# Wider stationary reads in the S products of a two-layer spectral convolution

### What is the reference?

```python
def _L0_conv_ref(X, W_res, b_res, fw0, fw1):
    res = X @ W_res + b_res
    X_ft = jnp.fft.rfft2(jnp.transpose(X, (0, 3, 1, 2)), s=(r, r), norm='ortho')
    top = jnp.einsum('bixy,ioxy->boxy', X_ft[:, :, :modes, :modes], w0)
    bot = jnp.einsum('bixy,ioxy->boxy', X_ft[:, :, r - modes:, :modes], w1)
    ...
    return jax.nn.silu(Xo + res)
def _L1_conv_ref(x, conv, skip_kernel, skip_bias):
    ...
    return spectral + skip
# x is (8, 256, 256, 64)
x = x + _L0_conv_ref(_gn(x), ...)
x = x + _L1_conv_ref(_gn(x), ...)
```

### What was edited?

From the ninth group of a layer on, a product reads 128 consecutive columns from its channel's first column on as the stationary operand, instead of the channel's own 99 or 93, and writes 128 PSUM rows. The rows behind 99 or 93 hold values of the next channel, and no instruction reads them. The tile `rows` is 32 columns longer and these are set to zero once, so that the last channel has 128 columns to read. The first eight groups are as before, as are the moving operand, the order and all waits.

```diff
-        rows_room = keep("rows", [P, 3 * 33 * C], F16)
+        rows_room = keep("rows", [P, 3 * 33 * C + 32], F16)
...
                 def _(v):
+                    nc.vector.memset(rows_room[:, 3 * 33 * C:], 0.0)
                     nc.vector.memset(ones[:, :], 1.0).then_inc(s_one, 1)
...
             K3 = 3 * Q16.shape[3]
+            taken = K3 if n < S_EARLY else P
             for u in range(CH // width):
-                last = nc.tensor.matmul(bank[0:K3, width * u:width * u + width],
-                                        Q16[:, o0 + u].rearrange("p a k -> p (a k)"),
+                last = nc.tensor.matmul(bank[0:taken, width * u:width * u + width],
+                                        rows_room[0:96, K3 * (o0 + u):K3 * (o0 + u) + taken],
                                         D16[:, P * half + w0:P * half + w0 + width], start=True, stop=True)
```

### What did one profiled run look like?

The page is one execution under the profiler, slowest core; times in us unless marked ns, Lnnn a source line. Parts: engine busy times, 40 slices in busy tenths (PEclk is TensorE's granted clock), DMA queues, the critical chain, the costliest instruction groups (busy, mean ns, idle before and its releaser), DMA issues. The chain is left out here.

```text
span 360.5 us, 7572 instructions; the slowest of 8 cores (353.9 to 360.5 us)
## 1 busy us (share of the span) xinstructions
PE 280.0 (78%) x2932; PEld 176.3 (49%) x2932; DVE 238.2 (66%) x790; ACT 179.3 (50%) x315; POOL 88.8 (25%) x92
## 2 busy tenths in 40 slices
PE   0559945973974699999999999787958888779992
PEld 0112511441432499886877878345425644444541
DVE  0078759937501581387795899795949857877961
ACT  1012411343311966787865645633457567874552
POOL 0000000004000018876878888900201000000000
PEclk9998998796989759999999999956896598978998
DMA  7997999999899964696977894770700088435877
GB/s 201 306 330 249 282 333 333 349 342 335 292 310 326 333 279 155 194 290 240 285 252 235 249 264 135 241 217 4 242 3 0 2 252 333 204 151 232 337 312 291
DMA packets 14232, 87.56 MB, mean 243 GB/s; under 512 B 1812, under 2 KB 2420, under 8 KB 6772
## 3 DMA queue, kind: packets, MB, share of 16 engines
q1 hardware_dynamic: 14196, 87.08, 72.7%
HBM read 68.20 MB, written 18.87 MB: 242 GB/s over the span
## 5 line engine op out<-in xcount | busy, mean ns | idle before, releaser
L1106 POOL TENSOR_TENSOR tiles<-tiles,act_out 128x512 f32<-128x512 f32 x64 | 80.3, 1272 | 25.0 <-ACT act_out L1070 24.5
L997 PE MATMUL Rp<-Wskip,xts 128*128 128x128 f32 x512 | 71.6, 285 | 4.0 <-PEq L601 2.8
L997 PEld LDWEIGHTS Rp<-Wskip,xts 128*128 128x128 f32 x512 | 68.8, 199 | 8.7 <-issue 3.9
L225 DVE BATCH_NORM_STATS2 bst<-tiles 128x6 f32<-128x64 f32 (+1 forms) x352 | 57.3, 240 | 8.1 <-POOL tiles L1106 8.0
L225 DVE BATCH_NORM_STATS2 rows<-tiles 128x6 f32<-128x256 f32 x128 | 42.2, 408 | 27.0 <-DMA tiles<-in_x 26.9
L580 DVE TENSOR_TENSOR S<-Sp,Sh 99x512 f16<-99x512 f32 (+1 forms) x56 | 37.5, 673 | 29.6 <-ACT Sh L573 29.6
L178 PE MATMUL Yp<-tiles,tab 128*64 128x512 f32 x128 | 35.3, 702 | 27.4 <-DMA tiles<-in_x 14.3
L1070 ACT ACTIVATE act_out<-Rp,itau 128x512 f32<-128x512 f32 x64 | 43.7, 684 | 19.5 <-PE Rp L1009 18.5
L573 ACT ACTIVATE Sh<-Sp,tab 99x512 f16<-99x512 f32 (+1 forms) x56 | 38.2, 685 | 21.4 <-PE Sp L565 17.2
L593 DVE STREAM_TRANSPOSE tiles<-tiles 128x512 f32<-128x512 f32 x64 | 41.6, 682 | 0.0
L1214 PE MATMUL Rp<-tiles,Wskip 32*64 32x512 f32 x512 | 38.6, 716 | 1.9 <-PEq L601 1.9
(11 more groups left out here) (162 smaller groups left out, 285.6 us busy)
## 6 DMA issues: line engine op xcount, KB each, us to landing
tiles<-in_x SPq DMA_DIRECT2D x11, 2048.0 KB, 19.2
xts<-in_xt SPq DMA_DIRECT2D x32, 512.0 KB, 5.4
out<-xts SPq DMA_DIRECT2D x11, 1024.0 KB, 4.9
tiles<-in_fw SPq DMA_DIRECT2D x4, 2048.0 KB, 18.7
more_weights_ahead<-in_fw SPq DMA_DIRECT2D x3, 2048.0 KB, 34.1
S<-in_conv SPq DMA_DIRECT2D x6, 1024.0 KB, 8.6
out<-rows SPq DMA_DIRECT2D x5, 1024.0 KB, 4.9
xts<-in_fw SPq DMA_DIRECT2D x1, 2048.0 KB, 13.7
```

The lines of the kernel that those rows point to most:

```text
L225: return nc.vector.bn_stats(bst[:, st, g, :], tiles.rearrange("p t b (w c) -> p (t b w) c", c=C)[:, :, 2 * g:2 * g + 2])
L997: last = nc.tensor.matmul(Rp[ch % BR][:, P * i:P * i + P], xts[:, u % XT, P * wp:P * wp + P], Wskip[:, :], start=i == 0, stop=False)
L1106: nc.gpsimd.tensor_tensor(chunk(ch), chunk(ch), act_out[:, ch % AO, :], ALU.add).then_inc(x1_ready, 1)
```

### How fast was the old version?

| what | value |
|---|---|
| median of 3 runs | 362.25 us (361.67 to 363.35) |
| the profiled execution: its own time | 362.26 us |
| the profiled execution: span of the slowest core | 360.5 us |
| TensorE busy, matmuls (PE) | 280.0 us, 78% |
| TensorE busy, weight loads (PEld) | 176.3 us, 49% |
| VectorE busy | 238.2 us, 66% |
| ScalarE busy | 179.3 us, 50% |
| GpSimd busy | 88.8 us, 25% |
| S products (L565), PE, bank Sp | 320 records, 27.8 us, 229 ns each |
| S weight loads (L565), PEld, bank Sp | 320 records, 23.7 us, 142 ns each |
| height products of layer 1 (L1233), PE | 512 records, 24.4 us, 201 ns each |
| weight loads of L1233, PEld, 93x128 float16 | 512 records, 20.1 us, 103 ns each |

### Did it help?

Run time went down by 0.6%.

The changed kernel took a median of 361.91 us in 20 runs, against 363.61 us for the kernel before in 20 runs beside it. The ratio is 0.994, with a 95% interval of 0.9913 to 0.9967: faster by 0.6%, about 2.2 us of the 362.25 us. (Ratios leave out runs that were longer as a whole, most of them with some cores at a lower granted clock; medians leave out none.)

A forecast was written before the change was run, and what follows sets the result against it. TensorE was taken to bound layer 0, a chain of waits through TensorE, ScalarE and VectorE layer 1. Savings of 1.0, 0.2, 0.6, 0.4 and 0.1 us, about 2.3 us, were cut to 2.0 us for waits: 360.2 us, range 358.2 to 362.2 us.

The forecast's parts named there:

- The cause of the gain: Steps 4 to 28, both passes: narrow loads hold up 64-column products; full width takes a group of eight from 0.36 to 0.23 us.
- The groups of four: Groups with 128 moving columns, both layers: about 0.01 us saved each; sixteen in layer 0 give 0.2 us, eight in layer 1 0.1 us.
- The size in layer 0: Layer 0, TensorE the limit: eight groups of eight save 1.0 us, sixteen of four 0.2 us.
- The way to the end of layer 0: End of layer 0's pass: most of the gain should reach it; some of the 2.3 us total lost to transfer and GpSimd waits.
- The size in layer 1: Layer 1, groups on the chain: three of eight at half clock 0.6 us, three at full clock 0.4, eight of four 0.1.
- The rival: Layer 1: TensorE idles longer, clock falls again, some 4 us lost, end 364.5 us; chance 0.06 for slower by over 0.5%.

### Why was the prediction right on the outcome, and which sizes were off?

**The cause of the gain.** It was predicted that a narrow stationary operand (99 or 93 columns) holds up TensorE's stream where only 64 columns move, that one of 128 columns doesn't, and that a group of eight S products would go from 0.36 to 0.23 us. Measured at full clock were 0.36 to 0.24 us in layer 0 and 0.36 to 0.23 us in layer 1. This is the main cause of the measured 0.6%: with only the groups of eight made wide the ratio to the kernel before was 0.9945 (0.9906 to 0.9985), as with the whole change (0.994), and with only the groups of four made wide it was 0.9998 (0.9959 to 1.0038). These two intervals still overlap; what tells the groups apart is their own time, 0.12 us less for each group of eight in layer 0 and nothing for one of four. That it is the full width and not just a changed read was shown by taking 127 columns: a load took 139 ns instead of 98 ns, eight products 0.44 us, and the kernel was slower than before by 0.8% (0.3% to 1.4%).

The Trainium skill, in "TensorE: Matmul & The Clock Gate", section "Weight-path perf modes — Fast Weight Load (FWL) and DoubleRow", says that a faster weight load is on "when the number of weights is 128 and the input dtype is not FP32". These runs agree, for float16 operands of 96 rows: a load of 127 columns took 139 ns and one of 128 took 98 ns.

**The groups of four.** The prediction gave each 0.01 us. In layer 0 they took 0.22 us before and after, so the 0.2 us of that term weren't there: behind 128 moving columns the narrow load was already hidden. In layer 1 the term was too small instead: most groups of four took 0.26 us with 93 columns and take 0.23 us. On cores with the same granted clock of 0.83, layer 1 fell by 0.4 us with only the groups of four made wide and by 1.2 us with only the groups of eight.

**The size in layer 0.** Predicted were 1.2 us. The stretch from the first skip product to the last S product of the layer fell from 58.25 to 57.47 us (medians over eight cores), 0.8 us, which agrees with eight steps that are 0.10 us shorter. The medians alone are weak, since with layer 0 left narrow the stretch took 57.9 us in another execution; the steps carry the reading. The term was too large by the groups of four and by a cost that the prediction didn't have: behind every second wide group of eight, the skip products held the stream for 0.94 instead of 0.89 us. In the kernel before they held it for 0.96 us in some steps with a narrow group of four (0.22 us), so this isn't peculiar to wide reads; its cause is open.

**The way to the end of layer 0.** The prediction kept back 0.3 us for waits on transfers and on GpSimd. From the last S product to the last skip product it was 47.4 us before and after, and from there to GpSimd's last sum 4.0 us before and after; so what was gained reached the end of the pass, and nothing was given back on the median core.

**The size in layer 1.** Predicted were 1.1 us; measured are 81.1 to 79.8 us, 1.3 us, over all eight cores, and 1.6 us (79.5 us) where layer 1 alone read 128 columns. Its terms were off in opposite ways. At half clock three groups each fell from 0.64 to 0.43 us as predicted, but the stretch that they share became only 0.45 us shorter and not 0.63 us: TensorE was ahead by then and waited 0.22 us for VectorE, which takes the low half of the group before last out of the bank. At full clock four groups in a row brought 0.27 us and not 0.5 us, as the waits for VectorE before two of them grew by 0.12 and 0.13 us. In the other direction, the prediction had counted only groups that lay on the chain of waits of the one profiled core, and each group of four at 0.01 us. On the slowest cores' chains of before and after, the S products' share fell from 1.8% to 1.4%, about 6.5 to 5.0 us, and the height products' from 3.0% to 2.7%, about 1 us, while ScalarE's and VectorE's parts on the S groups rose by 0.2% each, 0.7 us each. So TensorE lost its place as the limit for part of the way.

**The sum.** Layer 0's 0.8 us and layer 1's 1.3 us make 2.1 us, close to the 2.0 us forecast, but that is partly luck: one layer was forecast 0.4 us too high and the other 0.2 us too low, and the 0.3 us kept back for waits weren't needed. The measured gain, 1.2 to 3.2 us by its interval, couldn't have told such errors apart.

**The rival.** The strongest way to a slower kernel was that TensorE idles more in layer 1 and its clock falls once more. Something of this is there: three of eight cores of the changed kernel took 82.2 us for layer 1, the other five 79.0 to 80.0 us. The windows view for 70 us of layer 1, cores 1 and 4 (us, busy of PE, PEld, DVE, ACT, POOL, then granted clock, DMA share, GB/s):

```profile
269.50:339.50 70.00, 59.32 (x942) 33.67 (x942) 55.22 (x92) 44.98 (x76) 1.22 (x2) 0.77 0.47 187
```

```profile
271.70:341.70 70.00, 59.05 (x984) 34.19 (x992) 57.50 (x96) 46.50 (x78) 1.22 (x2) 0.81 0.51 196
```

A granted clock of 0.77 instead of 0.81, both between the two levels of 1.2 and 2.4 GHz (0.5 and 1.0 in the profile), is 0.04 x 70 / 0.5, or 5.6 us more at the lower level, with 2 to 3 us more for the layer. The prediction priced another stretch of some 6 us at half clock at some 4 us, which was too much (and 4 us on top of its 360.2 us would be 364.2 us, not 364.5 us). These three cores didn't make the kernel slower, and the slowest core of that execution (core 4) wasn't one of the three. Whether the wide reads bring such a core about is open: before the change no core had it, with layer 1 alone wide none of eight, with only the groups of four wide one (82.2 us, at 0.76 in such a window), with only the groups of eight wide two at a clock that was lower still (84.3 and 88.5 us, at 0.73 and 0.69 over the layer), and with 127 columns, the slower load, five took 82.4 to 85.7 us.

### What carries over to other kernels?

Where many short products each have a stationary operand of their own, compare the distance between their starts with that of neighbours whose operand is full width: here 0.36 us for eight with 93 columns stood beside 0.23 us for eight with 128. If the columns behind the operand may be read and the extra PSUM rows are free, reading on to exactly 128 needed no extra data movement here, and one column short of it was worse than leaving it narrow (0.44 against 0.36 us). It pays mainly where the moving side is too short to hide the load (0.12 to 0.13 us for eight products with 64 columns here, 0 to 0.03 us for four with 128), and the next wait, here for VectorE to free a bank, sets how much of it is kept.

### What did the runs show of the hardware?

The step at full width is sharp: a float16 load of 96 rows took 128 ns for 99 columns (the mean before), 139 ns for 127 and 98 ns for 128. Behind 128 moving columns in layer 0, the same three widths differ by no more than 0.02 us for four products (0.22 to 0.23, 0.24 and 0.22 to 0.23 us).

Two cores of one execution, each with 59 us of busy TensorE in the first 70 us of layer 1, had 0.77 and 0.81 of the full clock. At the lower one the same busy time held 942 products instead of 984; what set the two apart isn't shown.
